# One scale moved ahead of one gather unit in GpSimd's order: a graph layer's gathers beside a transformer block

## The chip, the cores and the metric

One core of one Trainium2 chip runs the kernel. The metric is the device time in microseconds of one execution, taken as the median of several.

## The reference

The function adds three branches on 3125 rows of 256 numbers: a GIN layer over 50000 edges (gather the rows of the sources, sum them per destination, two products with batch norms), a block of four transformer layers with linear attention, and a mixture of eight experts on the sum. The transformer layers are the stage at issue:

```python
xn = _layernorm(x)
agg = jax.ops.segment_sum(h[src], dst, num_segments=N)      # h = xn
for i in range(DEPTH):                                      # DEPTH = 4
    h = _layernorm(x, ln1_g[i], ln1_b[i])
    x = x + _linear_attn(h, Wq[i], Wk[i], Wv[i], Wo[i], bo[i])
    h = _layernorm(x, ln2_g[i], ln2_b[i])
    x = x + (gelu(h @ W1[i] + b1[i]) @ W2[i] + b2[i])
```

## The kernel before

Rows are held in X as 25 tiles of 125 rows, in NG = 5 groups of TG = 5 tiles. Products are made in three passes of float16 halves (a high part written by ScalarE, the residue by VectorE). All engines run programs written by hand, ordered by semaphores; `hold` is a wait with a small semaphore instruction behind it.

A layer has two phases. Phase A makes keys, queries and values and the context, group by group. Phase B is a pipeline of five steps, one per group g with n = 5 l + g. In a step TensorE makes FF1 of group g in eight chunks (`ff1`, from two PSUM bank pairs, so that chunk m waits for the residue of chunk m - 2, `g_lo`), attention out of group g + 1 (`attention_out`), FF2 of group g in five tiles (`ff2`), and the transposes of normalised rows (`turn`). VectorE adds the results to X, takes statistics (`tile_stats`, `moments`), and normalises: `normalise(U2, n + 1)` writes the second norm of group g + 1 into H2 (the buffer QS), `normalise(U1, ...)` the first norm of group g for the next layer into H1. The latter stands in VectorE's order behind the residue of chunk 0 of the next step (`gelu_lo`, L1535), ahead of that of chunk 1. Between moments and normalising stands `rstd`, three small operations on GpSimd (L368 to L372): variance plus epsilon, power -0.5, mean times scale.

The graph's edge sums are hidden in these steps. A step has RING = 6 units of 512 edges, each with its own buffer. For a unit the sync queue loads indices (`edges_of`, L291) when TensorE has used the unit of the step before; GpSimd waits for the indices and for the buffer, then issues four indirect DMAs (`gathers`, L451, EC = 4 of 128 rows each); VectorE builds a 0/1 matrix (`one_hot`); TensorE multiplies (`aggregate`, behind chunk u + 1 of FF1, units 0 to 5); VectorE adds (`sums`, L1408).

GpSimd's order in a step is: gathers of the next step's units 0 to 3, the second norm's scale, units 4 and 5, the first norm's scale, `split_a` (L420, L422: the residue of a slice of the next layer's weights). The sync queue's order in a step is: the load of the next weight slice (L313), which waits until `split_a` of the step before has freed the staging buffer, then the six index loads. A layer has five steps; four of them run through GpSimd's loop with gathers for a next step.

Of the kernel before, what the change touches and what calls it, by code (L numbers as in the profile page):

```python
# [47 lines left out]
RING = 6  # L48
# [21 lines left out]
def build(nc, a):  # L70
    ctx = ExitStack()
    with ctx:
# [157 lines left out]
        def hold(engine, semaphore, value):  # L230

            engine.wait_ge(semaphore, value)
            engine.sem_inc(S["held"], 1)
# [125 lines left out]
        def _(pool):  # L359
# [5 lines left out]
            def rstd(U, u):  # L365

                hold(pool, U.moments, (u + 1) * TG)
                pool.tensor_scalar(U.VE[:, :], U.MV[:, :, 1], 1.0, EPS, ALU.mult, ALU.add).then_inc(U.scales, 1)  # L368
                pool.wait_ge(U.scales, 3 * u + 1)
                pool.tensor_tensor(U.RS[:, :], U.VE[:, :], EXPO[:TT, 0:TG], ALU.pow).then_inc(U.scales, 1)  # L370
                pool.wait_ge(U.scales, 3 * u + 2)
                pool.tensor_tensor(U.MR[:, :], U.MV[:, :, 0], U.RS[:, :], ALU.mult).then_inc(U.scales, 1)  # L372
# [43 lines left out]
            def split_a(i, g):  # L416


                hold(pool, S["wa_split"], 3 * i + 1)
                pool.tensor_scalar(STA[:, :], STA[:, :], W_UP, 0.0, ALU.mult, ALU.add).then_inc(S["wa_split"], 1)  # L420
                pool.wait_ge(S["wa_split"], 3 * i + 2)
                pool.tensor_tensor(WAs[:, 1, ds(g * WAS, WAS)], STA[:, :], WAs[:, 0, ds(g * WAS, WAS)],  # L422
                                   ALU.subtract).then_inc(S["wa_split"], 1)
                hold(pool, S["wa_split"], 3 * i + 3)
                pool.sem_inc(S["wa_used"], 1)

            def split_b(i, g):

                hold(pool, S["wb_split"], 3 * i + 1)
                pool.tensor_scalar(STB[:, :], STB[:, :], W_UP, 0.0, ALU.mult, ALU.add).then_inc(S["wb_split"], 1)  # L430
                pool.wait_ge(S["wb_split"], 3 * i + 2)
                pool.tensor_tensor(WBs[:, 1, ds(g * WBS, WBS)], STB[:, :], WBs[:, 0, ds(g * WBS, WBS)],
                                   ALU.subtract).then_inc(S["wb_split"], 1)
                hold(pool, S["wb_split"], 3 * i + 3)
                pool.sem_inc(S["wb_used"], 1)
# [8 lines left out]
            def gathers(n, slots):  # L444

                for r in slots:
                    pool.wait_ge(idx_loaded[r], 16 * n + 16)

                    hold(pool, S["agg_mm"], n * RING + r + 1)
                    for c in range(EC):  # L450
                        pool.indirect_dma_start(  # L451
                            out=GAT[:, r, c, :], out_offset=None, in_=a["xn_hl"],
                            in_offset=bass.IndirectOffsetOnAxis(ap=IDXR[:, r, 2 * c:2 * c + 1].bitcast(U32), axis=0))\
                            .then_inc(gathered[r], 16)
# [3 lines left out]
            with pool.Fori(0, L) as l:  # L458

                def phase_a(g):  # L460
                    n = l * NG + g

                    pool.wait_ge(S["q_turned"], n * 3 + 1)
                    for j in range(TG):
                        pool.wait_ge(S["q_rinv"], 2 * n + (1 if j < 3 else 2))
                        pool.tensor_tensor(QN[:, j, :].rearrange("p (h c) -> p h c", h=HEADS),  # L466
                                           QS[:, j, :].rearrange("p (h c) -> p h c", h=HEADS),
                                           RINV[:, j, :].unsqueeze(2).to_broadcast([TT, HEADS, DH]), ALU.mult)\
                            .then_inc(S["q_norm"], 1)
                    split_b(n, g)  # L470

                phase_a(0)
                hold(pool, S["bo_loaded"], 16 * l + 16)
                pool.tensor_scalar(BO, BO, W_UP / HEADS, 0.0, ALU.mult, ALU.add).then_inc(S["bo_up"], 1)
                with pool.Fori(1, NG) as g:
                    phase_a(g)

                gathers(l * NG, range(EXTRA, 4))
                rstd(U2, l * NG)
                gathers(l * NG, range(4, RING))  # L480
                with pool.Fori(0, NG - 1) as g:
                    n = l * NG + g
                    gathers(n + 1, range(0, 4))
                    rstd(U2, n + 1)
                    gathers(n + 1, range(4, RING))
                    rstd(U1, n + NG)
                    split_a(n + NG, g)
                split_a(l * NG + 2 * NG - 1, NG - 1)
                gathers(l * NG + NG, range(EXTRA))
                rstd(U1, l * NG + 2 * NG - 1)  # L490
# [1437 lines left out]
```

## Time and profile before

| | us |
|---|---|
| median of 3 executions | 1856.6 (1850.58 to 1860.45) |
| profiled execution | 1856.39 |
| its span | 1854.6 |
| TensorE, VectorE, ScalarE, GpSimd busy | 1535.4, 1227.2, 972.2, 753.4 |
| chain that ended last, by engine | TensorE 45%, GpSimd 13%, VectorE 13%, issue 11%, DMA 8%, ScalarE 7% |

Times in a timeline are microseconds from the span's start. PE is TensorE, DVE is VectorE, ACT is ScalarE, POOL is GpSimd, SP is the sync engine; a q behind a name is the sequencer or DMA queue of that engine. A bracket at the end of a row tells how long the engine was idle ahead of it and what ended that. The mean granted clock of TensorE over the span is 0.944 of full speed.

### The profile page before, as it was taken

The page shows a single profiled execution, that of the slowest core. Times are in us where ns is not written, and L with a number is a line of the kernel's source. Part 1 is how long each engine was busy: PE and PEld are TensorE (multiplying, and loading weights), DVE is VectorE, ACT ScalarE, POOL GpSimd, SP SyncE. Part 2 cuts the span into 40 slices and gives each one's busy share as a digit, 9 for nine tenths or more (in the row PEclk, how much of TensorE's full clock was granted, in tenths as well). Part 3 has the DMA queues.
Part 4 walks back from the last instruction along what each step waited for, and adds up shares of the span by engine and source line. Part 5 has one row for each costly group of instructions (what it writes and reads, how often), then busy time and mean ns, then how long its engine had stood idle before and what let it go on. Part 6 is the DMA issues. An engine that isn't in the chain of part 4 may idle for free.

```text
span 1854.6 us, 41308 instructions
## 1 busy us (share of the span) xinstructions
PE 1535.4 (83%) x11587; PEld 1249.1 (67%) x11587; DVE 1227.2 (66%) x3626; ACT 972.2 (52%) x2287; POOL 753.4 (41%) x900
## 2 busy tenths in 40 slices
PE   0278699988789998969998887998887778999998
PEld 0156588876568786648887665887764566777776
DVE  4789677758867775967776796766544575554554
ACT  2765455646456564545566454555546634444443
POOL 3243666632466652356664336665421140000000
PEclk9999899999889999979999997999998858998999
DMA  2121232220133221022331112387531210000000
GB/s 97 47 67 32 76 86 81 81 54 19 44 82 86 74 77 38 28 59 75 84 85 52 46 32 67 84 74 73 53 67 63 71 55 1 14 8 6 14 14 15
DMA packets 66227, 101.14 MB, mean 55 GB/s; under 512 B 27684, under 2 KB 47162, under 8 KB 66106
## 3 DMA queue, kind: packets, MB, share of 16 engines
q0 software_dynamic: 23424, 63.99, 16.0%
q1 hardware_dynamic: 42682, 35.69, 6.7%
q8 instruction: 57, 0.93, 0.2%
q14 instruction: 64, 0.52, 0.1%
HBM read 93.24 MB, written 6.40 MB: 54 GB/s over the span
## 4 chain that ended last, share of the span: by engine, by line
PE 45%; POOL 13%; DVE 13%; issue 11%; DMA 8%; ACT 7%; DVEq 1%; SPq 1%; POOLq 0%; ACTq 0%
PE TM L567 19%; PE FFP L567 18%; POOL KV L451 8%; PE TM L643 3%; DMA QS<-in_x 2%; POOL RS L370 2%; PE PT L717 2%; ACT PT L967 2%; DMA X<-in_x 2%; ACT FT L965 2%; DMA QN<-xn_hl 1%; ACT HID L1029 1%; DVE QS L1255 1%; DVE H L1255 1%; DVE ST L1520 1%
## 5 line engine op out<-in xcount | busy, mean ns | idle before, releaser
L451 POOL DMA_INDIRECT KV<-xn_hl,IDXR x488 | 468.6, 960 | 252.0 <-issue 164.0
L567 PE MATMUL FFP<-FT,WBs 128*128 (+2 forms) x1920 | 288.0, 302 | 25.4 <-DVE HID L1535 14.7
L567 PE MATMUL TM<-WBs,HID 128*125 128x256 f16 x2400 | 278.5, 274 | 20.1 <-DVE X L1515 20.1
L567 PEld LDWEIGHTS TM<-WBs,HID 128*125 128x125 f16 x2400 | 264.6, 137 | 26.6 <-issue 13.7
L567 PEld LDWEIGHTS FFP<-FT,WBs 128*128 128x128 f16 x1920 | 188.6, 99 | 104.8 <-DVE HID L1535 18.8
L1078 ACT ACTIVATE HID<-FFP,PRM 128x375 f16<-128x375 f32 x320 | 168.2, 526 | 145.1 <-PE FFP L567 145.1
L965 ACT ACTIVATE FT<-PT,PRM 128x250 f32 (+3 forms) x240 | 132.4, 552 | 213.0 <-PE PT L559 213.0
L1535 DVE TENSOR_TENSOR HID<-FFP,HID 128x375 f16<-128x375 f32 x320 | 145.7, 478 | 56.8 <-ACT FFP L1080 55.7
L1208 ACT ACTIVATE HID<-FFP,EB 128x375 f16<-128x375 f32 (+1 forms) x160 | 83.7, 523 | 152.0 <-PE FFP L567 152.0
L567 PE MATMUL TM<-KV,HID 128*125 128x256 f16 (+1 forms) x1200 | 154.7, 277 | 6.0 <-DVE X L1843 3.9
L1080 ACT ACTIVATE FFP<-FFP,PRM 128x375 f32<-128x375 f32 x320 | 159.5, 498 | 0.0
L567 PE MATMUL TM<-WAs,FT 128*125 128x512 f16 x600 | 147.7, 389 | 12.7 <-DVE QS L1466 12.2
L567 PE MATMUL FFP<-FT,KV 128*128 (+2 forms) x960 | 146.6, 304 | 0.3 <-issue 0.3
L567 PEld LDWEIGHTS TM<-KV,HID 128*125 128x125 f16 x1200 | 133.3, 138 | 19.7 <-DVE X L1821 11.7
L466 POOL TENSOR_TENSOR QN<-QS,RINV 125x256 f32<-125x256 f32 x100 | 59.0, 615 | 211.6 <-DVE RINV L1478 211.6
L1515 DVE SCALAR_TENSOR_TENSOR X<-TM,X 125x256 f32 (+1 forms) x200 | 83.1, 417 | 79.8 <-PE TM L589 63.0
L1821 DVE SCALAR_TENSOR_TENSOR X<-TM,Z,X 125x256 f32 (+1 forms) x200 | 92.6, 477 | 60.8 <-PE TM L567 60.6
L643 PE MATMUL TM<-KV,OH 128*125 128x256 f16 x976 | 128.1, 275 | 4.1 <-DMA KV<-xn_hl,IDXR 2.9
L967 ACT ACTIVATE PT<-PT,PRM 128x250 f32<-128x250 f32 (+1 forms) x240 | 126.5, 527 | 0.0
L1262 DVE TENSOR_TENSOR FT<-PT,FT 128x500 f32 (+1 forms) x132 | 77.5, 587 | 69.8 <-ACT PT L967 69.3
L567 PEld LDWEIGHTS FFP<-FT,KV 128*128 128x128 f16 (+1 forms) x960 | 94.5, 100 | 41.3 <-issue 7.8
L559 PE MATMUL PT<-IDF,H 125*128 125x125 f32 x290 | 52.2, 322 | 81.3 <-DVE FT L1262 42.2
(227 smaller groups left out, 2720.2 us busy)
## 6 DMA issues: line engine op xcount, KB each, us to landing
STB<-in_wb SPq DMA_DIRECT2D x20, 410.0 KB, 3.4
KV<-xn_hl,IDXR POOLq DMA_INDIRECT x488
STA<-in_wa SPq DMA_DIRECT2D x25, 205.0 KB, 3.0
WBs<-in_mw SPq DMA_DIRECT2D x5, 819.5 KB, 4.3
X<-in_x SPq DMA_DIRECT2D x5, 625.0 KB
xn_hl<-KV SPq DMA_DIRECT2D x5, 625.0 KB
QS<-in_x SPq DMA_DIRECT2D x5, 625.0 KB
out<-X SPq DMA_DIRECT2D x5, 625.0 KB
```

Source lines behind the costliest of these rows:

```text
L451: pool.indirect_dma_start(out=GAT[:, r, c, :], out_offset=None, in_=a["xn_hl"], in_offset=bass.IndirectOffsetOnAxis(ap=IDXR[:, r, 2 * c:2 ...
L567: last = pe.matmul(out, lhs(x, k), rhs(y, k), start=(k == 0 and s == 0), stop=(not more and k == chunks - 1 and s == len(PASSES) - 1))
L643: last = pe.matmul(TM[:TT, u % 2, :D], OH[:, u, c, :], GAT[:, u, c, s * D:(s + 1) * D], start=(c == 0 and s == 0), stop=(c == EC - 1 and s ...
L965: act.activation(ft(0, c, g * GT + off, w), ps, ACT.Identity, bias=bias[:, c:c + 1], scale=scale[:, c:c + 1]).then_inc(U.hi, 1)
L967: act.activation(ps, ps, ACT.Identity, bias=bias[:, c:c + 1], scale=scale[:, c:c + 1]).then_inc(U.hi, 1)
L1078: act.activation(HID[:, 0, m, off:off + w], ps, ACT.Gelu, bias=PRM[:, 8 + m:9 + m], scale=1 / W_UP).then_inc(S["g_hi"], 1)
L1080: act.activation(ps, ps, ACT.Gelu, bias=PRM[:, 8 + m:9 + m], scale=1 / W_UP).then_inc(S["g_hi"], 1)
L1208: act.activation(HID[:, 0, 2 * q + m, off:off + w], ps, ACT.Gelu, bias=EB1[:, ds(e * KC + m, 1)], scale=1 / W_UP).then_inc(S["eg_hi"], 1)
L1262: v.tensor_tensor(FT[:, 1, :, ds(g * GT + off, w)], PT[:, i % 2, 0:500].rearrange("p (c w) -> p c w", c=KC)[:, :, :w], FT[:, 0, :, ds(g * ...
L1515: v.scalar_tensor_tensor(x, TM[:TT, j % 2, :D], scale, x, ALU.mult, ALU.add).then_inc(evac, 1)
L1535: v.tensor_tensor(HID[:, 1, m, off:off + w], FFP[:, 2 * (m % 2) + p, :w], HID[:, 0, m, off:off + w], ALU.subtract).then_inc(S["g_lo"], 1)
L1821: v.scalar_tensor_tensor(xt_, TM[:TT, j % 2, :D], CB[:, :, :].rearrange("p t e -> p (t e)")[:, ds(g * (TG * E) + e + j * E, 1)], xt_, ALU. ...
```

## The change

In the layers' loop on GpSimd, the second norm's scale is issued behind the gathers of units 0 to 2 instead of units 0 to 3. Unit 3 joins units 4 and 5 behind it. The call for the first group of a layer, outside the loop, stays as it is.

```diff
                 with pool.Fori(0, NG - 1) as g:
                     n = l * NG + g
-                    gathers(n + 1, range(0, 4))
+                    gathers(n + 1, range(0, 3))
                     rstd(U2, n + 1)
-                    gathers(n + 1, range(4, RING))
+                    gathers(n + 1, range(3, RING))
                     rstd(U1, n + NG)
                     split_a(n + NG, g)
```

## Rows read from the trace of the kernel before

**Rows 1.** The page, part 1: busy time, share of the span, instructions.

```profile
PE 1535.4 (83%) x11587; PEld 1249.1 (67%) x11587; DVE 1227.2 (66%) x3626; ACT 972.2 (52%) x2287; POOL 753.4 (41%) x900
```

**Rows 2.** Waits: who waited for whom, total us, times, longest.

```profile
DVE QS L1255 <- POOL MR L372: 57.6, 20, 5.4
...
PE FFP L567 <- DVE HID L1535: 14.7, 17, 2.4
...
SPq L313 <- POOLq L425: 453.2, 16, 30.5
```

**Rows 3.** Timeline of POOL, one step: start, duration, line, operation, idle before.

```profile
561.26 0.20 POOL L368 TENSOR_SCALAR VE<-MV 125x5 f32<-125x5 f32 x1 [1.61 <-DVE MV L1525]
...
569.32 1.07 POOL L451 DMA_INDIRECT KV<-xn_hl,IDXR  x1 [4.50 <-PE TM L643]
...
583.18 0.95 POOL L451 DMA_INDIRECT KV<-xn_hl,IDXR  x1 [0.30 <-issue]
...
588.18 0.95 POOL L451 DMA_INDIRECT KV<-xn_hl,IDXR  x1 [0.30 <-issue]
589.20 0.20 POOL L368 TENSOR_SCALAR VE<-MV 125x5 f32<-125x5 f32 x1
...
591.61 1.08 POOL L451 DMA_INDIRECT KV<-xn_hl,IDXR  x1 [0.66 <-issue]
...
602.02 0.20 POOL L368 TENSOR_SCALAR VE<-MV 125x5 f32<-125x5 f32 x1 [0.56 <-DVE MV L1525]
...
604.52 1.01 POOL L422 TENSOR_TENSOR WAs<-STA,WAs 128x410 f32 x1 [0.22 <-POOL STA L420]
609.99 1.07 POOL L451 DMA_INDIRECT KV<-xn_hl,IDXR  x1 [4.46 <-PE TM L643]
```

**Rows 4.** Timeline of the sync queue, the index loads of that step.

```profile
607.27 10.47 SPq L291 DMA_DIRECT2D IDXR<-in_edges  x6
```

**Rows 5.** Timeline of DVE in that step.

```profile
585.28 0.44 DVE L1525 BATCH_NORM_AGGREGATE MV<-ST 125x2 f32<-125x6 f32 x5
...
590.99 1.78 DVE L1255 TENSOR_SCALAR QS<-X,RS,MR 125x256 f32 x5 [3.46 <-POOL MR L372]
...
601.37 0.45 DVE L1525 BATCH_NORM_AGGREGATE MV<-ST 125x2 f32<-125x6 f32 x5
...
603.95 2.37 DVE L1255 TENSOR_SCALAR H<-X,RS,MR 125x256 f32 x5 [0.79 <-POOL MR L372]
```

**Rows 6.** Timeline of PE in that step, two of its waits.

```profile
594.10 2.83 PE L567 MATMUL TM<-WBs,HID 128*125 128x256 f16 x24 [0.82 <-DVE X L1515]
...
607.16 1.78 PE L567 MATMUL FFP<-FT,WBs 128*128 x12 [0.62 <-DVE HID L1535]
```

**Rows 7.** Timelines of POOL, PE and DVE around a pause, next step.

```profile
635.24 0.95 POOL L451 DMA_INDIRECT KV<-xn_hl,IDXR  x1 [1.75 <-issue]
...
643.83 0.20 POOL L368 TENSOR_SCALAR VE<-MV 125x5 f32<-125x5 f32 x1
...
649.02 1.77 PE L567 MATMUL FFP<-FT,WBs 128*128 x12 [1.72 <-DVE HID L1535]
...
667.86 0.45 DVE L1525 BATCH_NORM_AGGREGATE MV<-ST 125x2 f32<-125x6 f32 x5
```

**Rows 8.** Timeline of DVE, second norm's moments in the layer's first step.

```profile
544.71 0.45 DVE L1525 BATCH_NORM_AGGREGATE MV<-ST 125x2 f32<-125x6 f32 x5
```

**Rows 9.** Timeline of POOL, last layer, a late index load.

```profile
1278.42 1.07 POOL L451 DMA_INDIRECT KV<-xn_hl,IDXR  x1 [10.52 <-DMA IDXR<-in_edges]
```

**Rows 10.** Timeline of PE behind gaps; last row: window with busy time, clock.

```profile
705.05 0.43 PE L559 MATMUL PT<-IDF,H 125*128 125x125 f32 x2 [2.83 <-DVE FT L1262]
...
1279.56 2.42 PE L567 MATMUL FFP<-FT,WBs 128*128 x12 [2.43 <-DVE HID L1535]
...
1331.78 0.68 PE L559 MATMUL PT<-IDF,H 125*128 125x125 f32 x2 [2.83 <-DVE FT L1262]
...
1280.00:1285.00 5.00, 5.00 (x29) 3.88 (x27) 3.95 (x15) 1.94 (x5) 3.78 (x5) 0.66 0.66 84
```

## The prediction

> **What bounds the kernel now.** The page first: no engine is full over the span, so the limit has to be looked for inside a stage [rows 1]. The list of waits then names the stage that the change touches: VectorE's second norm (QS, L1255) waits 57.6 us in 20 pieces for the scale that GpSimd computes, and TensorE waits for VectorE's HID in pieces of up to 2.4 us, while the sync queue waits for GpSimd's L425 [rows 2]. The first line invites a gain; whether it is one depends on which wait ends last.
>
> So I read one step of the second layer on GpSimd from one first-norm scale (call its start R1) to the next: 561.26 to 602.02, 40.76 us [rows 3]. In it GpSimd waits twice only: 1.61 or 0.56 us ahead of R1 for VectorE's moments, and 4.5 us ahead of the first gather. The second wait belongs to GpSimd's own loop: split_a ends at 605.53, only then does the sync queue go on to the index loads (first at 607.27), and the gather follows at 609.99 [rows 3, 4]. The page puts that wait down to a TensorE aggregation, but the one that unit 0 needs was long done; the index load is what came last. R1 to first gather is thus a fixed 8.0 us. The rest of the step is gathers back to back, 16 of them, then the second norm's scale (start R2) with no idle time ahead of it (589.20, right behind the gather that ends at 589.13), then 8 more. GpSimd is the loop that sets the period, with 0.56 us to spare.
>
> VectorE shows the other half [rows 5]. The second norm's moments (M2) are done at 585.28 + 0.44 = 585.72, 3.48 us before R2. The norm idles 3.46 us for it. TensorE loses only 0.82 us to that, ahead of the next-but-one FF2 tile, because it has other products to do; and it loses 0.62 us at the fourth FF1 chunk (607.16), where it waits for the residue that VectorE queues behind the first norm, hence for R1 [rows 6]. From R1 to that chunk is 5.14 us, and from R1 to the next M2 585.72 - 561.26 = 24.46 us.
>
> A test that the trace has made for us: at 635.24 the gathers pause 1.75 us instead of 0.30. R1 then stands at 643.83, the period is 41.81, TensorE's wait at the fourth chunk grows to 1.72, and M2 ends at 668.31, again 24.48 us behind R1 [rows 7]. A delay of R1 isn't made up; M2 moves with it.
>
> **The change part by part.** No instruction is added or removed. Four gather issues (unit 3) go from before the scale to behind it; nothing moves on the sync queue, since the index loads keep their order and their buffers' conditions.
>
> (a) R2. Unit 2's gathers end at 583.18 + 0.95 = 584.13, so R2 could start there, but M2 ends at 585.72: where GpSimd waits for moments it starts 0.20 us behind them (601.82 to 602.02). R2 = M2 + 0.20 [rows 3, 5]. For VectorE that is 3.28 us earlier; for GpSimd it is a new wait of some 1.8 us (584.13 to 585.92), and queued behind the waiting instruction are the gathers of units 3 to 5, R1, split_a and, through it, the sync queue's next loads.
>
> (b) From R2 to R1. R2 to the next gather takes 591.61 - 589.20 = 2.41; twelve gathers take 584.13 - 569.32 = 14.81; the last end to the scale 0.07 (589.13 to 589.20) [rows 3]. R1 = M2 + 0.20 + 2.41 + 14.81 + 0.07 = M2 + 17.49.
>
> (c) The first norm's moments (M1) come no later than before, 601.82 - 585.72 = 16.10 behind M2, and up to 0.82 earlier as TensorE saves that wait. So they are ready ahead of R1, and GpSimd no longer waits there: the 0.56 us of slack is gone, and R1 itself is late next.
>
> (d) The new period: R1 to M2 24.46 plus 17.49 = 41.95, against 40.76: +1.19 per step. The loop that decides runs R1, first norm, FF1, attention out, M2, R2, three gather units, R1. In the first step of a layer nothing waits for an R1, so only R1 moves: M2 ends 545.16, R1 would be 562.65 instead of 561.26, +1.39 [rows 3, 8]. A layer has four such steps: 1.39 + 3 x 1.19 = 4.96; four layers 19.8. One step of the last layer waits 10.52 us for a late index load [rows 9]; its M2 is late as well, so I count nothing there: 18.6. The pause of 1.45 us beyond the usual comes once per layer, behind R2 in each case; so far some 0.4 of it fell into the spare 0.56 us, which is gone: +1.6. Sum +20.2 us.
>
> (e) The 0.82 us that TensorE saves per step is worth nothing: it then waits longer at the fourth chunk. That wait becomes 5.14 + 17.49 - (20.82 - 0.82) = 2.63 us (the chunk before it ended 606.54, 20.82 behind M2 [rows 5, 6]), some 1.9 in a layer's second group, and 3.3 to 4 behind a pause.
>
> (f) TensorE's clock. What such gaps cost is shown at both ends. Gaps of 1.72 at 649.02 and 2.83 at 705.05 leave the work behind them at full rate (12 matmuls 1.77, two transposes 0.43); a gap of 2.43 at 1279.56 and one of 2.83 at 1331.78 do not: 12 matmuls take 2.42, the two transposes 0.68, and the granted clock is 0.66 from 1280 to 1285, that is the lower level, 1.2 GHz, for part of it [rows 7, 10]. 0.34 of 5 us missing is 1.7 us per fall, and it lies between R1 and M2, on the loop. Five gaps of 2.4 to 2.9 us stand in the dense part of the layers (the 2.83 one stands in all four): two were followed by a fall, three were not. There are 16 new or longer gaps: three of about 1.9, nine of about 2.6, and four behind a pause, of 3.3 to 4. Bounds: none falls, 0; all fall, 16 x 1.7 = 27. I take 2 in 5 of the nine and three or four of the long ones, seven in all: +12 us.
>
> A page of the Trainium skill would go to the upper end: "TensorE: Matmul & The Clock Gate", section "HAM oscillation — how this bites in real kernels", tells of a loop whose waits between bursts of matmuls throttled the array again in every pass. By that all 16 fall. The three gaps of 2.83 us without a fall speak against it as a rule for this size of gap.
>
> (g) GpSimd's small operations for the second norm will run beside VectorE's work (L1262, L1515) instead of beside an idle VectorE. The first norm's already run beside FF1 residues: its H starts 1.93 us behind R1 (603.95), QS 1.79 behind R2 (590.99) [rows 3, 5]. At most 0.14 us per step, 2 us in all; I take 0, and nothing is to be had below it, as the start hangs on M2 alone.
>
> Sum against the profiled execution (1856.39, 1854.6 of it span; the median of the runs is 1856.6): 1856.4 + 20.2 + 12 = 1888.6, say 1888.
>
> **The rivals.** *Faster.* The norm's idle time is a bound after all: TensorE gets back 0.82 us in each of 16 steps, -13 us, 1843. It decides if R1 can come later without TensorE noticing, that is if more than 1.4 us of spare time lay ahead of the fourth chunk. For it: 57.6 us of waiting is the largest wait on VectorE for GpSimd. Against it: a wait of 0.62 stands there already, and 1.72 after the pause, with M2 following [rows 6, 7].
>
> *No difference.* R1 gets later but M2 does not follow fully, as TensorE has the first three chunks done 0.8 us earlier: between 0 and a third of the sum, 1856 to 1865. Against it stands 24.46 and 24.48 at two different waits.
>
> *The clock stays up.* The longer loop alone: 1856.4 + 20.2 = 1877. Lies within the forecast's range.
>
> *The clock falls in every step.* 1856.4 + 20.2 + 27 = 1904. For it: 2 of 5; the same place in each step.
>
> **How the numbers follow.** Longer loop with none to about ten falls, 1873 to 1894: 0.68, its likeliest value 1888. Every step falls, 1904: 0.12. No difference: 0.12. Faster: 0.08. The range reaches from 1864 (into the no-difference case) to 1906. Half a per cent, 9.3 us, is about what a measurement of this kernel can tell from no change: faster 0.08, same 0.12, slower 0.80.
>
> **What would show it.** Right: VectorE's wait for the second norm's scale is down to almost nothing; GpSimd waits some 1.8 us for the moments ahead of the second norm's scale and not at all ahead of the first norm's; R1 to R1 is 41.9 us, or 43.6 where the clock fell; TensorE's wait at the fourth chunk is about 2.6 us. Wrong: R1 to M2 shorter than 24.4 us (TensorE's head start counts), moments ready before unit 2 ends, or a wait of GpSimd for M1.

## The result and the profile after

The changed kernel takes 1879.8 us, median of four runs (1875.5 to 1881.3), against 1853.6 before (1847.7 to 1860.5): a ratio of 1.0118, 95% interval 1.0081 to 1.0156. The forecast was 1888, range 1864 to 1906. The profiled execution is 1881.32 us with a span of 1879.5, so 24.9 us above the one read for the prediction.

The waits of the changed kernel (total us, times, longest), the lines that answer to [rows 2]:

```profile
POOL VE L368 <- DVE MV L1525: 42.9, 19, 3.6
...
DVE H L1255 <- POOL MR L372: 36.7, 20, 3.9
PE FFP L567 <- DVE HID L1535: 34.3, 16, 3.9
...
DVE QS L1255 <- POOL MR L372: 14.6, 16, 4.4
```

The wait that invited the change is mostly gone: QS for its scale, 57.6 us before, is 14.6, and most of that stands in the first groups of the layers, which the change doesn't touch. In its place GpSimd waits 42.9 us for moments (13.6 before the change), the first norm's H waits 36.7 for its scale (14.5 before), and TensorE waits 34.3 for VectorE's residue instead of 14.7. The two lines of the kernel before that [rows 2] doesn't show:

```profile
DVE H L1255 <- POOL MR L372: 14.5, 19, 1.8
...
POOL VE L368 <- DVE MV L1525: 13.6, 18, 1.9
```

One step of the second layer on GpSimd (start, duration, line, operation, idle before), as in [rows 3]:

```profile
572.02 0.20 POOL L368 TENSOR_SCALAR VE<-MV 125x5 f32<-125x5 f32 x1
...
580.06 1.08 POOL L451 DMA_INDIRECT KV<-xn_hl,IDXR  x1 [4.47 <-PE TM L643]
...
596.70 0.20 POOL L368 TENSOR_SCALAR VE<-MV 125x5 f32<-125x5 f32 x1 [1.79 <-DVE MV L1525]
...
599.12 1.08 POOL L451 DMA_INDIRECT KV<-xn_hl,IDXR  x1 [0.65 <-issue]
...
614.04 0.20 POOL L368 TENSOR_SCALAR VE<-MV 125x5 f32<-125x5 f32 x1
...
622.24 1.07 POOL L451 DMA_INDIRECT KV<-xn_hl,IDXR  x1 [4.68 <-PE TM L643]
```

R1 stands at 572.02 and 614.04, 42.02 us apart; before it was 40.76. Ahead of R2 there is a wait of 1.79 us that was not there, and ahead of R1 there is none. VectorE in that step, as in [rows 5]:

```profile
596.05 0.45 DVE L1525 BATCH_NORM_AGGREGATE MV<-ST 125x2 f32<-125x6 f32 x5
...
598.50 1.78 DVE L1255 TENSOR_SCALAR QS<-X,RS,MR 125x256 f32 x5 [0.19 <-POOL MR L372]
...
615.99 2.37 DVE L1255 TENSOR_SCALAR H<-X,RS,MR 125x256 f32 x5 [2.27 <-POOL MR L372]
```

M2 ends 596.50, 24.48 us behind R1, as before; QS now idles 0.19 us, not 3.46, and H 2.27, not 0.79. TensorE, around the fourth FF1 chunk of three steps, as in [rows 6] and [rows 10]:

```profile
299.44 2.30 PE L567 MATMUL FFP<-FT,WBs 128*128 x12 [2.12 <-DVE HID L1535]
301.52 1.91 PE L643 MATMUL TM<-KV,OH 128*125 128x256 f16 x8
...
610.36 3.38 PE L567 MATMUL FFP<-FT,WBs 128*128 x24 [0.62 <-DVE FT L1262]
...
619.20 1.78 PE L567 MATMUL FFP<-FT,WBs 128*128 x12 [2.11 <-DVE HID L1535]
620.81 1.03 PE L643 MATMUL TM<-KV,OH 128*125 128x256 f16 x8
...
661.25 2.29 PE L567 MATMUL FFP<-FT,WBs 128*128 x12 [2.18 <-DVE HID L1535]
663.34 1.91 PE L643 MATMUL TM<-KV,OH 128*125 128x256 f16 x8
```

Two stretches of five us behind such a wait (window, its length, busy us of PE, PEld, DVE, ACT, POOL, then granted clock, DMA share, GB/s):

```profile
299.40:304.40 5.00, 4.96 (x26) 3.77 (x27) 3.08 (x9) 1.81 (x4) 1.55 (x2) 0.66 0.19 44
...
619.00:624.00 5.00, 4.80 (x39) 3.94 (x40) 3.35 (x11) 2.89 (x7) 1.46 (x2) 1.00 0.23 43
```

The wait at the fourth chunk is 2.1 us in both; behind the first the clock was at its lower level, 1.2 GHz, for part of the time (0.66; called a fall here), behind the second it stayed up. Steps with a fall are 43.7 us from R1 to R1, steps without 42.0.

**Where the 24.9 us went**, by R1 in both timelines (R2 of a layer's first group, R1 of its five groups): the four first steps of the layers are 6.9 us longer. Eleven steps between R1 and R1 give 15.3: 11 x 1.25 for the longer loop and three falls of 1.66, less 3.5 for the pauses, which are gone. The twelfth, with the late index load, is 3.2 shorter (43.70 for 46.93), as the load came less late. The last steps of the layers, from the fourth R1 to the fifth, are 11.1 longer: 36.50 before in three layers of four (38.12 with a fall in the fourth); after, 38.17 with one fall, 39.85 twice with two, and 40.85 in the last layer, with two as well. The phases between the layers give -0.6, what lies ahead of the first layer -0.25, and what follows the last R1, which the change doesn't touch, -4.3. The sum is 24.9. One of the falls in a last step, behind a gap that stood there before too, and the late load of the changed kernel:

```profile
720.25 0.61 PE L559 MATMUL PT<-IDF,H 125*128 125x125 f32 x2 [2.84 <-DVE FT L1262]
...
1305.35 1.07 POOL L451 DMA_INDIRECT KV<-xn_hl,IDXR  x1 [7.73 <-DMA IDXR<-in_edges]
```

### The profile page after: what moved, and what is told of

Read it like the earlier page. It is cut to its first block, busy times and chain, and to the rows that moved or that the text cites. A ratio compares the mean times of both kernels' runs of the same rounds, so it can differ in the third digit from the quotient of the medians.

```text
span 1879.5 us, 41308 instructions
## 1 busy us (share of the span) xinstructions
PE 1541.6 (82%) x11587; PEld 1252.7 (67%) x11587; DVE 1229.5 (65%) x3626; ACT 973.1 (52%) x2287; POOL 755.5 (40%) x900
## 3 DMA queue, kind: packets, MB, share of 16 engines
q0 software_dynamic: 23424, 63.99, 15.3%
## 4 chain that ended last, share of the span: by engine, by line
PE 45%; POOL 13%; issue 12%; DVE 12%; ACT 8%; DMA 7%; DVEq 2%; SPq 0%; POOLq 0%; ACTq 0%
PE FFP L567 21%; PE TM L567 15%; POOL KV L451 9%; PE TM L643 4%; POOL RS L370 2%; DMA QS<-in_x 2%; ACT PT L967 2%; ACT FT L965 2%; PE PT L717 2%; DMA QN<-xn_hl 1%; DVE ST L1520 1%; PE PT L559 1%; ACT HID L1029 1%; DVE H L1255 1%; DVE X L1515 1%
## 5 line engine op out<-in xcount | busy, mean ns | idle before, releaser
L567 PE MATMUL FFP<-FT,WBs 128*128 (+2 forms) x1920 | 294.3, 307 | 52.7 <-DVE HID L1535 34.3
L567 PE MATMUL TM<-WBs,HID 128*125 128x256 f16 x2400 | 283.1, 277 | 10.0 <-DVE X L1515 10.0
L567 PEld LDWEIGHTS TM<-WBs,HID 128*125 128x125 f16 x2400 | 270.1, 139 | 13.7 <-issue 13.7
L643 PE MATMUL TM<-KV,OH 128*125 128x256 f16 x976 | 132.3, 281 | 3.8 <-DMA KV<-xn_hl,IDXR 2.6
```

Source lines behind the costliest of these rows:

```text
L567: last = pe.matmul(out, lhs(x, k), rhs(y, k), start=(k == 0 and s == 0), stop=(not more and k == chunks - 1 and s == len(PASSES) - 1))
L643: last = pe.matmul(TM[:TT, u % 2, :D], OH[:, u, c, :], GAT[:, u, c, s * D:(s + 1) * D], start=(c == 0 and s == 0), stop=(c == EC - 1 and s ...
```

## The experiments

All ratios are against runs of the kernel before on the same chip. The step is R1 to R1 in layers one to three (the late load apart).

| kernel | us | ratio | interval | step, us |
|---|---|---|---|---|
| the change: scale behind 12 gathers | 1879.8 | 1.0118 | 1.0081 to 1.0156 | 42.0, with a fall 43.7 |
| e1: behind 14 | 1845.7 | 0.9934 | 0.9911 to 0.9956 | 39.95 |
| e2: before, weight load later | 1848.2 | 0.9953 | 0.9934 to 0.9973 | 39.95 to 40.15, with a pause 40.6 |
| e3: change, weight load later | 1881.0 | 1.0124 | 1.0089 to 1.0160 | 41.97, with a fall 43.67 |
| e4: change, wait filled | 1875.2 | 1.0093 | 1.0060 to 1.0125 | 41.97 |
| e5: behind 8 | 1987.1 | 1.0677 | 1.0640 to 1.0714 | 48.5 to 49.8 |
| e6: change, first norm later | 1847.0 | 0.9911 | 0.9884 to 0.9939 | 40.0 to 40.45 |
| e7: e6, weight load later | 1846.0 | 0.9912 | 0.9888 to 0.9936 | 39.7, a layer's first 40.1 |
| e8: e1, weight load later | 1846.6 | 0.9922 | 0.9896 to 0.9949 | 39.97 |
| e9: e8, first norm later | 1838.6 | 0.9889 | 0.9862 to 0.9916 | 39.4 to 39.7 |

**e1, half a unit less.** Two of unit 3's four gathers stand ahead of the scale, two behind. For this `gathers` takes the columns as a third argument (not shown) and waits for the indices and the buffer with column 0 only.

```diff
-                    gathers(n + 1, range(0, 4))
+                    gathers(n + 1, range(0, 3))
+                    gathers(n + 1, (3,), range(2))
                     rstd(U2, n + 1)
+                    gathers(n + 1, (3,), range(2, EC))
                     gathers(n + 1, range(4, RING))
```

> The second norm's scale stands behind 14 single gathers of a step instead of 16 (before) or 12 (the change); nothing else differs from the kernel before. Loop theory (the period is the larger of GpSimd's own round and the round R1, first norm, FF1, M2, R2, remaining gathers, R1): 14 gathers end some 25.4 us behind R1, 0.7 behind the moments M2, so no wait is added; R1 follows after 2.4 + 10 gathers of 1.23 = some 40.2 us, against 40.76 before and 42.0 with the change. About -0.5 us per step and some more in each layer's first step: 8 to 10 us faster than before, 1843 to 1847. Rival (each gather moved behind the scale costs a quarter of what the four cost together): +12 us, 1866. Rival (only the clock falls cost): no wait of TensorE at the fourth FF1 chunk grows, so the same as before.

GpSimd's timeline of a step of e1, R2 and R1:

```profile
585.36 0.20 POOL L368 TENSOR_SCALAR VE<-MV 125x5 f32<-125x5 f32 x1
...
599.97 0.20 POOL L368 TENSOR_SCALAR VE<-MV 125x5 f32<-125x5 f32 x1 [0.33 <-DVE MV L1527]
```

R2 comes straight behind the gathers, and GpSimd waits 0.33 us for M1: both waits are nearly balanced, and the kernel is 0.66% faster than before where the change, which moves twice as many gathers, is 1.18% slower. What the order costs isn't proportional to what is moved; between these two orders the scale comes to stand ahead of its moments.

**e2, the other end of GpSimd's round.** The kernel before, with the sync queue's weight load behind the index loads.

```diff
                 with sp.Fori(0, NG - 1) as g:
-                    next_wa(l, g)
                     edges_of(l * NG + g + 1)
+                    next_wa(l, g)
```

> The kernel before, with the sync queue's load of the next weight slice put behind the six index loads of a step instead of ahead of them, so that the index loads no longer wait for split_a. Loop theory: GpSimd's wait ahead of the first gather falls from 4.5 to about 1.5 us, its round gets 3 us shorter, and GpSimd then waits for the moments ahead of the first norm's scale (0.56 grows to about 2 or more). The period falls from 40.76 to what TensorE and VectorE need, about 40.0: 8 to 13 us faster, 1841 to 1846. Rival (GpSimd's sum of work and waits is the time): 3 us in each of 16 steps, 48 us faster. Rival (the index loads don't wait for split_a but for TensorE's aggregation, as the waits view says): no change.

GpSimd's timeline of a step of e2:

```profile
587.30 0.20 POOL L368 TENSOR_SCALAR VE<-MV 125x5 f32<-125x5 f32 x1
...
601.19 0.20 POOL L368 TENSOR_SCALAR VE<-MV 125x5 f32<-125x5 f32 x1 [1.65 <-DVE MV L1525]
...
603.70 1.01 POOL L422 TENSOR_TENSOR WAs<-STA,WAs 128x410 f32 x1 [0.22 <-POOL STA L420]
606.49 1.07 POOL L451 DMA_INDIRECT KV<-xn_hl,IDXR  x1 [1.78 <-PE TM L643]
```

The wait ahead of the first gather falls from 4.46 to 1.78, so it was the index load behind the weight load that set it, not the aggregation that the waits view names before and after. GpSimd then waits 1.65 us for M1: the step is 40.0, 0.8 us shorter, not 3. By the ratio that is 8.7 us of the whole, at the low end of the 8 to 13 expected.

**e3, the same move in the changed kernel.** Same diff, on top of the change.

> The changed kernel with the same move of the weight load on the sync queue. Loop theory: the first gather starts 3 us earlier, but GpSimd then waits 3 us longer for the moments ahead of the second norm's scale (1.8 grows to about 4.8); the period stays at 42.0 us and the time at that of the changed kernel, within 4 us, some 22 to 26 us above before. Rival (the change is slow because GpSimd has too little time): 3 us per step come back, and it is as fast as the kernel before or faster.

GpSimd's timeline of a step of e3:

```profile
573.83 1.06 POOL L422 TENSOR_TENSOR WAs<-STA,WAs 128x410 f32 x1 [0.22 <-POOL STA L420]
576.59 1.07 POOL L451 DMA_INDIRECT KV<-xn_hl,IDXR  x1 [1.70 <-DMA IDXR<-in_edges]
...
596.01 0.20 POOL L368 TENSOR_SCALAR VE<-MV 125x5 f32<-125x5 f32 x1 [4.62 <-DVE MV L1525]
...
613.33 0.20 POOL L368 TENSOR_SCALAR VE<-MV 125x5 f32<-125x5 f32 x1
```

The first gather comes 2.8 us earlier behind split_a, and the whole of it is waited out ahead of R2 (4.62 for 1.79). The step and the time are those of the changed kernel. GpSimd's amount of work doesn't bound the changed kernel; the round through M2 does.

**e4, TensorE's wait filled.** In the steps of groups 1 to 4 the aggregation of unit 1 is made twice in a row, with the same result (again is 1 for unit 1 there).

```diff
-                for c in range(EC):
+                for c in [c for _ in range(again + 1) for c in range(EC)]:
                     for s in range(2):
                         last = pe.matmul(TM[:TT, u % 2, :D], OH[:, u, c, :], GAT[:, u, c, s * D:(s + 1) * D],
```

> The changed kernel; in the steps of groups 1 to 4 TensorE makes the aggregation of unit 1 twice (8 more matmuls, 0.87 us, same result), just ahead of its wait at the fourth FF1 chunk. The wait of 2.1 us is then about 1.2 us long, the loop is as long as before. If the falls of the clock come from these waits and cost 1.7 us each (6 of 16 in the changed kernel's trace): none or one fall behind them, about 8 to 10 us faster than the changed kernel, some 14 us above before, and no step of 43.7 us in the trace. If the falls don't hang on the waits or cost nothing: the same time as the changed kernel, some 24 us above before.

TensorE in a step of e4:

```profile
612.77 1.91 PE L643 MATMUL TM<-KV,OH 128*125 128x256 f16 x16
615.88 1.77 PE L567 MATMUL FFP<-FT,WBs 128*128 x12 [1.20 <-DVE HID L1535]
617.49 1.03 PE L643 MATMUL TM<-KV,OH 128*125 128x256 f16 x8
```

The stretch from e4's last R1 to the end (window, length, busy us of PE, PEld, DVE, ACT, POOL, granted clock, DMA share, GB/s):

```profile
1366.14:1877.00 510.86, 443.66 (x3041) 344.76 (x3041) 268.25 (x645) 235.91 (x476) 43.82 (x41) 0.88 0.10 29
```

The same stretch in the changed kernel:

```profile
1378.60:1879.50 500.90, 434.38 (x3041) 339.33 (x3041) 268.09 (x645) 236.01 (x476) 44.54 (x41) 0.89 0.10 30
```

The matmuls behind the wait now run at full rate. The loop keeps its 41.97 us, and none of the eleven plain steps is 43.7: the falls come from these waits. The edit makes them shorter and gives TensorE more work ahead of them at once, and doesn't tell the two apart. The last R1 stands at 1366.14 instead of 1378.60, 12.5 us earlier: the 8 to 10 expected are there, as two falls fewer at the 2.84 us gap of the last steps and a late load that is 2.9 us longer here about cancel. In the time of the whole kernel only about 5 us are seen, within the noise (17 us above before by the ratio, where some 14 were expected): in its profiled execution the stretch behind the layers, the same in both, took 510.9 us for 500.9. That stretch alone moves by some eleven us between the profiled executions of kernels that don't touch it.

**e5, a unit further.** The scale behind units 0 and 1 only.

```diff
-                    gathers(n + 1, range(0, 4))
+                    gathers(n + 1, range(0, 2))
                     rstd(U2, n + 1)
-                    gathers(n + 1, range(4, RING))
+                    gathers(n + 1, range(2, RING))
```

> The second norm's scale stands behind two of the six gather units, not three or four; nothing else differs from the kernel before. Loop theory: GpSimd waits some 6.7 us for the moments ahead of the second norm's scale, then 16 gathers of 1.24 us stand between it and the first norm's scale: R1 to R1 is 24.46 + 0.20 + 2.41 + 19.8 + 0.07 = 46.9 us plus 1.7 where the clock falls; TensorE waits some 7 us at the fourth FF1 chunk. Per step +6.2 us in 16 steps, 99 us, and up to 27 us for the clock: 1950 to 1982. Rival (a unit moved behind the scale costs what the first one cost, 24 us): 1904. Rival (the sum of GpSimd's work alone counts): no further loss.

TensorE in a step of e5:

```profile
607.23 3.31 PE L567 MATMUL FFP<-FT,WBs 128*128 x12 [6.66 <-DVE HID L1535]
610.33 1.72 PE L643 MATMUL TM<-KV,OH 128*125 128x256 f16 x8
```

The time is 125 us above before, 126 by the ratio, at the upper end of what was expected (96 to 128 above the 1853.6 of the result; the kernel before took 1861.7 on this chip). The wait at the fourth chunk is 6.7 to 7.2 us, and the matmuls run at the lower clock behind all sixteen of these waits. Two stretches of this step, the last two us of the wait and the four behind it (columns as above):

```profile
605.00:607.00 2.00, 0.00 (x0) 0.00 (x0) 2.00 (x5) 0.00 (x0) 0.59 (x1) 0.50 0.02 5
607.00:611.00 4.00, 3.77 (x16) 2.51 (x17) 2.16 (x6) 1.44 (x4) 0.58 (x1) 0.50 0.31 52
```

The clock is at its lower level, 1.2 GHz, before the wait ends and for four us behind it. Twelve matmuls take 3.31, not 1.77, and R1 to M2 is 26.0 to 27.3 us in these steps, not 24.46: a fall costs 1.5 to 2.9 us here, against 1.7 behind waits of 2.1.

**e6 and e7, the loop opened on VectorE.** The changed kernel, GpSimd's order as it is; VectorE normalises for the first norm two FF1 chunks later. e7 has the weight load behind the index loads as well.

```diff
-                    if m == 0 and before:
+                    if m == 2 and before:
                         normalise(U1, n + NG - 1, g - 1, H1)
```

> The changed kernel, GpSimd's order untouched; on VectorE the first norm's normalising stands behind the residue of FF1 chunk 2 instead of chunk 0, so that TensorE's fourth chunk no longer waits for R1. Loop theory: R1 at M2 + 17.5 is then early enough for every chunk, the loop through R1 is open; TensorE's wait at the fourth chunk is gone, with it the clock's falls there, and the period is GpSimd's own round without waits, some 40.2 us instead of 42.0. 25 to 38 us faster than the changed kernel and 5 to 13 us faster than before: 1842 to 1852. Rival (the order on GpSimd costs by itself, whatever VectorE does): as slow as the changed kernel, 1880.

> The kernel of the late normalising with the changed order on GpSimd, and the weight load on the sync queue behind the index loads. Loop theory: GpSimd's round is 3 us shorter and no longer the bound either; the period is what TensorE's products need with their waits for attention out, some 39.3 us: 10 to 16 us faster than the late normalising alone, 1830 to 1840, the fastest of all. Rival (something else, such as VectorE's order, holds the step at 40 us): no faster than the 14-gather kernel, 1845.

GpSimd's timeline of e6, R2 and R1 and the gather behind it:

```profile
584.50 0.20 POOL L368 TENSOR_SCALAR VE<-MV 125x5 f32<-125x5 f32 x1
601.79 0.20 POOL L368 TENSOR_SCALAR VE<-MV 125x5 f32<-125x5 f32 x1
...
609.91 1.10 POOL L451 DMA_INDIRECT KV<-xn_hl,IDXR  x1 [4.71 <-PE TM L643]
```

TensorE's waits in a step of e7:

```profile
557.54 3.37 PE L567 MATMUL FFP<-FT,WBs 128*128 x24 [0.53 <-DVE FT L1262]
...
580.03 0.86 PE L567 MATMUL TM<-M,FT 128*125 128x256 f16 x6 [0.43 <-DVE X L1515]
...
581.66 2.83 PE L567 MATMUL TM<-WBs,HID 128*125 128x256 f16 x24 [0.55 <-DVE X L1515]
```

With the same order on GpSimd the changed kernel is now 0.9% faster than before, not 1.2% slower. The wait at the fourth chunk is gone, in the steps of the table GpSimd hardly waits for moments (0.29 us once), and its round of 40.0 to 40.45 is the step. This shows that R1 reached TensorE through VectorE's order. What the later normalising gives with 16 gathers ahead of the scale was not run, so how much of the 0.9% is its own isn't known. e7 was expected 10 us faster still and is not: its ratio is that of e6, and its steps are 39.7, a layer's first 40.1, not 39.3. I had counted TensorE's two waits for attention out, 1.0 us, and left out the one ahead of the first FF1 chunk, 0.53 to 0.62 us, which is about the difference; no run tests it. And in each layer's first step its R1 still has 12 gathers ahead of it.

**e8 and e9, what adds up.** e8 is e1 with the weight load behind the index loads; e9 has e6's edit too.

> Scale behind 14 gathers and the weight load behind the index loads, both of which alone gave steps of 39.95 us. Loop theory: the floor of 39.95 is R1 to M2 (24.46) plus M2 to the first norm's moments (15.3) plus 0.20, through TensorE and VectorE; GpSimd has time to spare in both, so together they give the same step, 39.9 to 40.0, and the time of either, 1843 to 1849. Rival (each takes away a cost of its own): the gains add, 8 + 9 us, 1838.

> Late normalising on VectorE, weight load behind the index loads, scale behind 14 gathers: the three that took the loop apart, together. Loop theory: the steps are TensorE's own 39.7 us as with the late normalising and 12 gathers, and in a layer's first step the first norm's scale no longer has 12 gathers ahead of it, so that step is some 1.3 us shorter (51.9 instead of 53.2 from the layer's first scale). About 5 us faster than 1846, 1838 to 1843, and the fastest of all. Rival (TensorE's clock and the rest of the kernel hide gains of this size): 1844 to 1848, no different from the others.

e8 gains nothing over e1: 39.97 us a step, as either edit alone. With the loop opened as well, e9 has the lowest ratio here, 1838.6 us, 1.1% below before, with steps of 39.4 to 39.7; its interval overlaps those of e6 and e7, so that it is the fastest isn't shown by the time. The steps do show what was expected of it: from a layer's first scale to its first R1 it takes 51.3 to 51.8 us, where e7 takes 53.2 to 53.3.

## Why the prediction came out as it did

*The loop (a to d, but for the pauses in d)* held: R2 0.20 us behind M2, twelve gathers behind it, no wait ahead of R1, R1 to M2 24.48, a step of 42.02 where 41.95 was forecast. e3, e5 and e6 show each side of it: time given to GpSimd is waited out ahead of R2, another unit makes the step 48.5 to 49.8 us with the clock's falls in it, and without VectorE's coupling the same order no longer makes TensorE wait. In the first steps of the layers the loss is 6.9 us, 5.6 forecast.

*The rivals.* "Faster" asked for spare time ahead of the fourth chunk. There is none until e6 makes it. "No difference" asked that TensorE's head start shorten R1 to M2; it stayed 24.48. "The clock stays up" gave 1877, nearer to the measured 1879.8 than the forecast's 1888, but there were falls; that it came near is luck.

*The step that failed is in (d): the pauses.* They were to cost 1.6 us more, all 1.45 us of each on the loop. They aren't there: in the twelve gathers behind R2 no issue is late in any layer. That is some 3.5 us less than before in the steps, and some 0.7 in a first step. A pause stood in kernels with 16 gathers ahead of the scale (before, e2), four in each, always at the second gather behind it and 96 gathers apart; with 8, 12 or 14 ahead there is none. Why they go was not tried and stays open.

*The late load* was taken to cost the same in both; GpSimd waits 7.73 us for it in the changed kernel's profile, 2.8 less than before, 3.2 us of step. All the other profiles have it at the same place too, with 9.0 to 11.2 us (e3 9.4, e4 10.7, with the changed order), so the 7.73 is likely that one execution's own; this isn't shown.

*(e) was mis-sized*: the wait at the fourth chunk is 2.11 us, not 2.63. TensorE keeps little of the 0.82 us, some 0.2, as it now waits 0.62 for the second norm's last residue ahead of the first FF1 chunk.

*(f), the clock*: seven falls at that wait were forecast for 12 us; there were six of 16, 10 us. That the count came near is in part luck: three or four of the seven were to stand behind pauses, with waits of 3.3 to 4 us, and no pause came. There was one wait of that size, 3.87 us, behind the late load; the other five falls stand behind waits of 2.1 to 2.2 us. By size, in the changed kernel and e3 together: none of 8 behind waits of 1.66 to 1.72, ten of 22 behind 2.06 to 2.21, both behind 3.8 to 3.9; and none of the sixteen waits of 0.78 to 1.45 us at that place in e4. What wasn't forecast is three more falls in the last steps of the layers, behind the 2.84 us gap that stood there before too: four of four in the changed kernel, one of four before. They don't need the wait at the fourth chunk: e6 has no such wait and four falls there, e8 none; what decides stays open. The loop that I set against the sum, from the Trainium skill, "TensorE: Matmul & The Clock Gate", section "HAM oscillation — how this bites in real kernels", waits some 3 to 5 us for its data in every pass and is throttled each time. e5 agrees, sixteen falls behind sixteen waits of 6.7 to 7.2 us. That all 16 would fall here was my step from there to shorter waits, and it was wrong: at 2.1 us it is less than half.

So the sum of 32 us was forecast and 24.9 came: the loop 20.6 us for 18.6; the clock 16 for 12, a third of it at another place; and the pauses, the late load and the stretch behind the layers, together 12.6 us against the forecast, of which the last two probably belong to the one execution that was profiled.

## What to carry to other kernels

A long wait on one engine isn't the price of the work ahead of it: follow what is queued behind the moved instruction until the chain closes, and compare the two rounds. In an in-order queue a good place for a short operation is where its input is just ready; a few gathers earlier it makes everything behind it wait. Of the four orders tried here (16, 14, 12 and 8 gathers ahead) the best was the one that splits a unit. Where two loops are nearly balanced, cutting one coupling (a normalise behind two more chunks) can turn an order that loses 1.2% into one that gains 0.9%, as much as the best order gave (0.7%, the intervals overlap).

## What the runs showed that I had not expected

The gathers' pause of 1.45 us, 96 issues apart, stands in the two kernels with 16 gathers ahead of the scale and in none of the nine others. Gathers that continue a unit, with no wait ahead of them, follow the scale in 1.93 us (e1, 585.36 to 587.29) instead of 2.41. And the stretch behind the layers, untouched by all kernels here, takes from 499.6 us (e2) to 510.9 (e4) at a mean granted clock of 0.90 and 0.88, some eleven us that no edit made; effects of half a per cent are better read in the steps than in the total.
